# Attention head slots laid out by halves of the keys: 64-row products in pairs, the weighted sums one step later, fewer doubled maxima

## What was changed

- The key slots are laid out by halves: a head has a slot of 512 columns, with keys 0 to 511 at partitions 0 to 63 and keys 512 to 1023 at partitions 64 to 127. A query slot holds the head's rows twice, at 0 and at 64, and has no zeros. Every product of peaks and scores is then over 64 rows or fewer (48, 51, 8 or 11).
- A step takes the scores of one half from one side and a peak product of the other half from the other side, next to each other, and then once more with the sides exchanged. The two parities of a step are now two pairs of heads on opposite halves of the keys.
- The weighted sums run one step later, between the two pairs, into bank 6 or 7 by group; probabilities are kept four steps deep.
- Steps with two peaks: 3 and not 8. So the last peak comes at step 49 and not 44; the steps beside the loop (gather, projection, router) move later. The turn of maxima follows the last peak by `TURN_AFTER` steps or stands at `8*g - TURN_BEFORE`, whichever is earlier, as before.
- TensorE fills 12 slots and not 10 (4 of queries and not 2). The convolution heads are loaded by 16 DMAs a group and not 8. GpSimd no longer clears the query slots.
- The 32 products of line 1304 are gone.

```diff
-SLOTS = [("k", 0, 0), ("q", 0, 0), ("k", 1, 0), ("k", 0, 1), ("k", 1, 1),
-         ("q", 0, 1), ("k", 0, 2), ("k", 1, 2), ("k", 0, 3), ("k", 1, 3)]
+SLOTS = [("q", 0), ("k", 0), ("k", 1), ("q", 1), ("k", 2), ("k", 3), ("q", 2), ("k", 4), ("k", 5), ("q", 3), ("k", 6), ("k", 7)]
-TWO_PEAKS = (0, 1, 3, 7, 12, 17, 22, 27)
+TWO_PEAKS = (0, 1, 3)
 TURN_AFTER, TURN_BEFORE = 3, 4
+KEEP_AFTER = 2
...
+        def rows_of(a, half, extra=PARTS):
+            return slice(HALF * half, HALF * half + m_row(a) + extra)
+        def half_of(s, par):
+            return s // BT ^ par
+        def key_tile(s, par):
+            return BT * half_of(s, par) + s % BT
...
+            def peak_half(n, bank, half):
+                _, a, _, h, qt = peak_of(n)
+                rows = rows_of(a, half, 0)
+                return mm(ps[:, bank + half, :], qslot[a][rows, h, tile(qt)], kslot[a][rows, h, :], start=True, stop=True)
...
-                for pair in range(GH // 2):
-                    h = GH * (g % GROUPS) + 2 * pair + par
-                    ins = mm(ps[:, score_bank(n), pair * OWN:(pair + 1) * OWN], kslot[a][:, h // 2, tile(s)],
-                             qslot[a][:, own_slot(h), :], start=True, stop=True)
+                rows = rows_of(a, half_of(s, par))
+                for m in range(GH // 2):
+                    h = GH * (g % GROUPS) + 2 * par + m
+                    ins = mm(ps[:, score_bank(n), m * OWN:(m + 1) * OWN], kslot[a][rows, h, tile(s % BT)],
+                             qslot[a][rows, h, :], start=True, stop=True)
...
+            for t in range(KT * ALL_G):
+                g, s = divmod(t + 1, KT)
+                peak = RING_STEPS[t][0] if RING_STEPS[t] and RING_STEPS[t][0][0] == "peak" else None
+                if peak:
+                    bank = peak_start(peak[1])
+                if g < ALL_G:
+                    key_scores(g, s, 0)
+                if peak:
+                    peak_half(peak[1], bank, half_of(s, 1))
+                if t:
+                    sums(*divmod(t - 1, KT))
+                if g < ALL_G:
+                    key_scores(g, s, 1)
+                if peak:
+                    peak_half(peak[1], bank, half_of(s, 0)).then_inc(S["ring_full"], 1)
+                for item in RING_STEPS[t][1 if peak else 0:]:
+                    ring_work(*item)
+                for step in beside.get(t, ()):
+                    step()
+            sums(ALL_G - 1, KT - 1)
...
-            for i in range(6):
-                beside_the_end(64 * (i % 2), MROW + PARTS, i % 2)
-            for i in range(2):
-                beside_the_end(0, P, i)
...
-                if 2 <= step:
-                    act.wait_ge(S["av_steps"], step - 1 if a == 0 else max(step - 3, min(step - 1, KT * GROUPS)))
+                if step >= 4:
+                    act.wait_ge(S["av_steps"], step - 3)
...
+                for side in range(2):
+                    at = HALF * side + m_row(g // GROUPS)
+                    h = GH * (g % GROUPS)
+                    sp.dma_start(qslot[g // GROUPS][at:at + PARTS, h:h + GH, :].rearrange("p k (m q) -> p (k m) q", q=P),
+                                 m_t[:, g % 2, :]).then_inc(m_loaded[g % 2], 16)
```

More of the change, by code:

```diff
@@ L49 @@
 VW = 32
-THREE_BANKS = 2 * 49
-UP_AT = (52, 54, 57, 60)
+THREE_BANKS = 2 * 55
+UP_AT = (54, 56, 58, 60)
 EPS0, EPS1 = 1e-5, 1e-6
@@ L264, in build @@
         eps1 = sb("eps1", [P, 1])[:, :]
-        kslot = [sb(f"kslot{a}", [P, PAIRS, SEQ], BF16) for a in range(2)]
+        kslot = [sb(f"kslot{a}", [P, HEADS, BLK], BF16) for a in range(2)]
         qslot = [sb("qslot0", [P, HEADS, OWN], BF16)[:, :, :],
@@ L378, in probs_of @@
             if a == 0:
-                return qk2[:, step % 2, at:at + width]
+                return (qk2, qk)[step % 4 // 2][:, step % 2, at:at + width]
             return flat(qk2).bitcast(BF16)[:, step % 4 * GH * OWN + at:step % 4 * GH * OWN + at + width]
@@ L759, in expert_bias @@
                 dve.wait_ge(S["acc_ready"], 1)
[L761 to L764, removed]
+            beside = {44: (lambda: heads_out(0),), 47: (expert_norm,), 49: (expert_normed,), 51: (keep_out1,),
+                      53: (route_start,), 55: (route_probs, lambda: route_best(3, 4)),
+                      56: (lambda: route_best(5, 6), route_difference), 58: (route_gates,), 59: (keep_gates,),
+                      61: (expert_bias,)}
             def ring_work(kind, n):
@@ L1050, in fill_slots @@
                         pe.wait_ge(landed["sel_k"], 16)
-                        pe.wait_ge(S["k_parts_kept"], s + 1)
+                        pe.wait_ge(S["k_parts_kept"], 2)
                         for part in range(PARTS):
-                            at = (part * FILLED + u) * P
-                            ins = mm(ps[:, bank, :], sel_k[:, at:at + P], k_parts[:, part, blk(s)], start=part == 0,
-                                     stop=part == PARTS - 1)
+                            at = (part * FILLED + n // 2) * P + n % 2 * HALF
+                            for side in range(2):
+                                ins = mm(ps[HALF * side:HALF * (side + 1), bank, :], sel_k[:, at:at + HALF],
+                                         k_parts[:, part, blk(side)], start=part == 0, stop=part == PARTS - 1)
                     else:
@@ L1060, in fill_slots @@
                             for part in range(PARTS):
-                                at = (part * FILLED + 2 * u + m) * P
-                                ins = mm(ps[:, bank, m * OWN:(m + 1) * OWN], sel_q[:, at:at + P], q_parts[:, part, :],
-                                         start=part == 0, stop=part == PARTS - 1)
+                                at = (part * FILLED + n) * P + m * HALF
+                                for side in range(2):
+                                    ins = mm(ps[HALF * side:HALF * (side + 1), bank, m * OWN:(m + 1) * OWN],
+                                             sel_q[:, at:at + HALF], q_parts[:, part, :], start=part == 0, stop=part == PARTS - 1)
                     ins.then_inc(S["slots_ready"], 1)
@@ L1114, in ring_bank, with peak_start, peak_scores @@
                 return 2 * (at % 2)
-            def peak_scores(n):
-                g, a, _, h, qt = peak_of(n)
-                if n % (2 * GH) == 0:
+            def peak_start(n):
+                g, a, m, h, _ = peak_of(n)
+                if a == 0 and h < BY_PE:
+                    pe.wait_ge(S["slots_kept"], slots_before(n))
+                elif m == 0:
                     if a:
-                        pe.wait_ge(slots_loaded[g % GROUPS], 16 * 2 * GH)
-                    elif g < len(SLOTS_OF):
-                        pe.wait_ge(S["slots_kept"], SLOTS_OF[g])
+                        pe.wait_ge(slots_loaded[g % GROUPS], 16 * 4 * GH)
                     else:
                         pe.wait_ge(p_loaded, 16 * 4)
[L1126 to L1131, removed]
+                return ring_bank()
+            def peak_half(n, bank, half):
+                _, a, _, h, qt = peak_of(n)
+                rows = rows_of(a, half, 0)
+                return mm(ps[:, bank + half, :], qslot[a][rows, h, tile(qt)], kslot[a][rows, h, :], start=True, stop=True)
+            def peak_scores(n):
+                bank = peak_start(n)
+                for half in range(2):
+                    ins = peak_half(n, bank, half)
                 ins.then_inc(S["ring_full"], 1)
@@ L1158, in sums @@
                 a, step = g // GROUPS, KT * g + s
-                if s == 0 and g:
-                    pe.wait_ge(S["o_kept"], g)
+                if s == 0 and g == 1:
+                    pe.wait_ge(S["bq_kept"], 1)
+                if s == 0 and g >= 2:
+                    pe.wait_ge(S["o_kept"], g if g > GROUPS else g - 1)
                 if s == 0 and g % GROUPS == 0:
@@ L1164, in sums @@
                 for i in range(GH):
-                    ins = mm(ps[VW * i:VW * (i + 1), 7, 0:OWN], va[a][:, s, GH * (g % GROUPS) + i, :],
-                             probs_of(a, step, (i % 2) * 2 * OWN + (i // 2) * OWN, OWN), start=s == 0, stop=s == KT - 1)
+                    ins = mm(sums_bank(g)[VW * i:VW * (i + 1), :], va[a][:, key_tile(s, i // 2), GH * (g % GROUPS) + i, :],
+                             probs_of(a, step, i * OWN, OWN), start=s == 0, stop=s == KT - 1)
                 ins.then_inc(S["av_steps"], 1)
@@ L1207, in gated_bias @@
                 ins.then_inc(S["bias_psum"], 1)
-            steps = ((36, lambda: gather(0)), (39, lambda: project(0, "o", "wo_ready")),
-                     (49, turn_out1), (51, route), (58, turn_gates), (60, gated_bias),
+            steps = ((38, lambda: gather(0)), (46, lambda: project(0, "o", "wo_ready")),
+                     (51, turn_out1), (53, route), (59, turn_gates), (61, gated_bias),
                      *((UP_AT[n], lambda n=n: up(n // FC, n % FC // 2, (n % 2,))) for n in range(len(UP_AT))))
@@ L1582, in exps @@
```

(23 more changed lines are left out.)

87 lines of the change are left out of this document (33 added, 54 removed).

## The program it belongs to

```python
x = L0_attn_x                                  # (2, 1024, 128), float32
xn = _layernorm(x)
x = x + _L0_attn_ref(xn, ...) + _L0_ffn_ref(xn, ...)   # one head of 128, then gated FFN
xn = _layernorm(x)
x = x + _L1_attn_ref(xn, ...) + _L1_ffn_ref(xn, ...)

# _L1_ffn_ref, attention in float32, 16 heads of 8, then top 2 of 8 experts
scores = einsum('bhqd,bhkd->bhqk', q, k) / sqrt(8)
ctx = einsum('bhqk,bhkd->bhqd', softmax(scores), v)
out1 = _layernorm(x + ctx @ Wo + bo)
h = gelu(out1 * msk @ We1[e] + be1[e]); acc = acc + (h @ We2[e] + be2[e]) * gate   # e = 0..7
return _layernorm(out1 + acc)

# _L1_attn_ref: a width-3 convolution along the sequence, then 16 heads of 8 in bfloat16
qkv = (xs @ qkv_w.T).reshape(b, s, 3, d)
scores = einsum('bhqd,bhkd->bhqk', q, k) / scale
o = einsum('bhqk,bhkd->bhqd', softmax(scores), v)
```

## Baseline

| what | value |
|---|---|
| time, median of three runs | 301.48 us |
| profiled execution, slowest core | 301.5 us, span 299.7 us |
| spans of the eight cores | 298.8 to 299.7 us, granted TensorE clock 1.00 on all |
| PE, DVE, ACT busy in the span | 283.4, 192.4, 190.7 us |
| peak scores, L1130 | 128 products of 512 columns |
| scores for the exponentials, L1152 | 256 products of 256 columns |
| weighted sums, L1165, float32 and bfloat16 | 256 and 128 instructions |
| maxima, L672, DVE | 64, mean 1221 ns |
| exponentials, L1581, ACT | 128, mean 600 ns |
| chain that ended last | PE 66%, DVE 18%, ACT 11% |

### Profiler output for the unedited kernel

How to read it: one execution, slowest core, us unless ns; L and a number is a source line. 1 busy time by engine, 2 the same in 40 slices (tenths; PEclk the granted TensorE clock), 3 DMA queues, 4 the chain that set the end, 5 groups by cost and what they waited for, 6 DMA issues and landing times.

```text
span 299.7 us, 4767 instructions; the slowest of 8 cores (298.8 to 299.7 us)
## 1 busy us (share of the span) xinstructions
PE 283.4 (95%) x1752; PEld 160.9 (54%) x1752; DVE 192.4 (64%) x360; ACT 190.7 (64%) x353; POOL 57.7 (19%) x96
## 2 busy tenths in 40 slices
PE   7999999989999999899879999999999899989998
PEld 2455554537455556597635534343344444459994
DVE  3967994989605302336997798887889983514215
ACT  2489875776625537516476376676779699985442
POOL 0093060030003504101041838110110110000000
DMA  6993301000001000000126651029100000000000
GB/s 136 329 291 28 121 1 52 0 0 2 0 0 45 10 0 0 3 0 0 31 78 125 149 167 52 9 25 273 20 1 4 2 1 1 2 0 2 0 3 18
DMA packets 13495, 14.85 MB, mean 50 GB/s; under 512 B 5400, under 2 KB 10016, under 8 KB 13088
## 3 DMA queue, kind: packets, MB, share of 16 engines
q1 hardware_dynamic: 13472, 14.55, 18.6%
HBM read 13.06 MB, written 1.44 MB: 48 GB/s over the span
## 4 chain that ended last, share of the span: by engine, by line
PE 66%; DVE 18%; ACT 11%; issue 3%; DMA 1%; POOL 0%; ACTq 0%; DVEq 0%; POOLq 0%
PE ps L842 12%; DVE neg_m L672 8%; PE ps L1130 7%; PE ps L1152 6%; ACT qk L1581 6%; PE ps L1165 6%; PE ps L1227 5%; PE ps L832 5%; PE ps L1285 5%; PE ps L855 5%; PE ps L983 3%; PE ps L961 3%; PE ps L918 2%; PE ps L973 1%; DMA big<-in_L_attn_x 1%
## 5 line engine op out<-in xcount | busy, mean ns | idle before, releaser
L1581 ACT ACTIVATE qk<-ps 128x512 f32<-128x512 f32 (+1 forms) x128 | 73.5, 600 | 20.3 <-PE ps L1152 19.6
L672 DVE TENSOR_REDUCE neg_m<-ps 128x1 f32<-128x1024 f32 x64 | 76.0, 1221 | 11.0 <-PE ps L1130 10.6
L842 PE MATMUL ps<-we,wf 128*128 128x512 f32 x128 | 57.1, 594 | 0.0
L842 PEld LDWEIGHTS ps<-we,wf 128*128 128x128 f32 x128 | 23.5, 190 | 25.3 <-issue 24.9
L1329 ACT ACT_TABLE_LOAD x23 | 29.5, 1283 | 1.1 <-PEq L1917 0.7
L1152 PE MATMUL ps<-qslot,kslot 128*128 128x256 bf16 x128 | 24.4, 275 | 0.0
L1152 PE MATMUL ps<-qk,kslot 128*128 128x256 bf16 x128 | 23.0, 275 | 0.4
L1152 PEld LDWEIGHTS ps<-qslot,kslot 128*128 128x128 bf16 x128 | 10.1, 97 | 20.0 <-ACT qk L1581 9.9
L1130 PE MATMUL ps<-kslot,qslot 128*128 128x512 bf16 x64 | 19.1, 380 | 1.6 <-ACT kslot L1521 0.9
L1165 PE MATMUL ps<-qk,wf 128*32 128x256 f32 x256 | 20.5, 391 | 0.0
L1617 ACT ACTIVATE qk<-ps,cols 128x256 f32<-128x256 f32 x32 | 12.8, 473 | 11.8 <-PE ps L1227 11.7
(11 more groups left out here) (242 smaller groups left out, 451.2 us busy)
## 6 DMA issues: line engine op xcount, KB each, us to landing
we<-in_L_ffn_We SPq DMA_DIRECT2D x2, 1024.0 KB, 7.1
wf<-in_wf SPq DMA_DIRECT2D x1, 1280.0 KB, 17.5
rot<-in_rot SPq DMA_DIRECT2D x1, 1024.0 KB, 12.2
wf<-in_wf SPq DMA_DIRECT2D x1, 1024.0 KB, 14.9
w<-in_w SPq DMA_DIRECT2D x1, 960.0 KB, 9.6
kp_dram<-big SPq DMA_DIRECT2D x12, 64.0 KB
kslot<-kp_dram SPq DMA_DIRECT2D x2, 384.0 KB, 5.7
w<-in_w SPq DMA_DIRECT2D x1, 580.0 KB, 19.1
```

The costliest lines, as they stand in the source:

```text
L672: v.tensor_reduce(neg_m[:, g % 2, at:at + 1], pair, AX.X, ALU.max, negate=True).then_inc(S["ring_free"], 1)
L842: ins = mm(ps[:, bank, :], wf[:, at:at + P], src[:, blk(fc)], start=fc == 0, stop=fc == FC - 1)
L1581: fn(probs_of(a, step, par * 2 * OWN, 2 * OWN), ps[:, score_bank(n), :], ACT.Exp, scale=HEAD_SCALE[a]).then_inc(S["probs_done"], 1)
```

## On the chip

Change in run time: +16.5%.

The kernel after takes 350.93 us (median of 4 runs, 350.48 to 353.18) beside 301.6 us for the kernel before: a ratio of 1.165, 95% interval 1.160 to 1.170. It is slower by 49 us. The prediction was 294.0 us. The profiled execution of the kernel after took 353.2 us.

A forecast was written before the change was run, and what follows sets the result against it. TensorE was taken to set the float32 half's pace, then all three engines together at about 1.25 us a step. Gains 9.6 + 4 less costs 6 and 1, near 7 us, gave 294.0 us, range 288.5 to 299.5 (8 in 10).

The forecast's parts named there:

- Peaks and scores overlap on opposite sides, a step falls from 1.55 to about 1.25 us.: Float32 steps: 0.98 us of peaks and scores fall to about 0.5, row changes cost 0.1 to 0.2.
- Over 32 steps 9.6 us, and 4 more from fewer two-peak steps.: First 32 steps: 0.3 us saved in each, plus about 4 us from five fewer two-peak steps waiting for VectorE.
- The later 32 steps gain nothing.: Last 32 loop steps: already at 1.2 to 1.3 us each, so no gain was expected.
- The turned maxima come late, about 1 us for each of seven groups.: Maxima at 8g-4, two shorter steps before scores need them, loads over 3 us: some 6 us net lost.
- The last peaks beside the gather and two more slots cost about 1 us.: Last peaks run beside the gather and two more slots are filled: together about 1 us lost.
- The sum itself: Whole kernel: 9.6 + 4 - 6 - 1, near 7 us gained, with 294.0 us predicted.
- less something: Whole kernel: an unsized deduction from the gain of near 7 us, for engines in lockstep.
- The removed last products are off the path.: Last products removed by the change: off the path of the output, with no gain counted.
- The strongest way to the other side, 304 us,: 64-row products gain little between full-row sums, steps stay near 1.5 us, maxima waits add; any slowdown over 0.2% had chance 0.10.

The follow-up runs named there:

- run 12: Not a run number: 12 counts float32 steps. That run: changed kernel, 128 rows everywhere, eight two-peak steps and steps beside the loop put back; 321.1 us, 1.064.

## Afterwards

### Why the prediction was wrong

The change made the kernel slower by 49.3 us (301.6 to 350.9), where 294 us was forecast. Two causes of like size are shown. The first was not in the sum at all, and of the second only a part, the waits for the loads of the maxima.

**Products of few rows: 21.5 us.** With all of the change in place but every peak and score over 128 rows (the scores proper are left out there, as each product then adds two halves of the keys), the kernel took 329.4 us, 21.5 less. The kernel before with nothing changed but 8 and 11 rows for the bfloat16 heads took 323.0 us, 21.3 more. In that run TensorE's granted clock fell from 1.00 to 0.50 (1.2 GHz) at 220 us, while TensorE was busy 15.84 of the 16 us before, and stayed there for some 70 us; a step took 1.54 us before the edit, 1.75 with few rows at the full clock, and 3.05 at 0.50. So most of the cost of few rows there is the clock. In the changed kernel the clock is 0.50 from 176 to 193 us and from 214 to 315 us. The forecast took every duration at the clock of the trace before. It had no term for a clock that falls when products use fewer rows. How it falls, by the idle rows themselves or by the changes between kinds of product, is not settled; with 33 rows in place of 48, and the same kinds, the clock of the cores was 0.83 to 0.87 and not 0.87 to 0.89, which speaks for the rows.

**The new order and slots: 27.6 us.** With 128 rows everywhere and the clock near 1.00 the changed kernel is still 27.6 us above before. With the eight two-peak steps and the steps beside the loop back at their places it is 19.4 us above, at a clock of 1.00. The wait of a peak for free banks moved ahead of the scores of its step, so that each turn and each second peak holds up scores, exponentials and sums: behind one turn TensorE stood for 1.16 us and ScalarE for 1.39 us. In that run 12 float32 steps, with a turn or a second peak, took 3.03 to 3.10 us each, where the long steps of before took 1.8 to 2.4, while the plain ones took 1.54 to 1.56 in both; this makes 12.5 of the 19.4 us. That the place of the wait does it is read from the traces; no run moved it back. The other 8.3 us came with the fewer doubled maxima, net of 6 us that the doubled ones themselves cost in this order: the last maxima and the last split stood before the norm ahead of the experts.

Point by point:

- *"Peaks and scores overlap on opposite sides, a step falls from 1.55 to about 1.25 us."* Right for plain steps at the full clock: 1.23 us from sums to sums with 48- and 51-row products, which start 0.01 us apart. The step that failed is its extension to all 32 float32 steps. From step 18 the peaks belong to the bfloat16 heads and have 8 rows; beside 51 rows they don't overlap. There a step took 1.84 us at the full clock and 3.16 at 0.50, and steps 18 to 32 took 43.4 us and not 23.5. With 48 rows for these heads they took 31.9 us, still at a clock that is partly 0.50.
- *"Over 32 steps 9.6 us, and 4 more from fewer two-peak steps."* Steps 4 to 18, the only float32 steps with pairs of one kind behind the first ones, and mostly at the full clock, gained 1.2 us. Most steps there took 1.2 to 1.6 us, but a turn still took 2.6. Fewer doubled maxima did help here: with the eight two-peak steps back, over 128 rows, steps 4 to 18 took 6 us more. In steps 0 to 4, still with two peaks, 7.5 us became 12.2.
- *"The later 32 steps gain nothing."* They lost 19 us. With 128 rows everywhere, at a clock near 1.00, they still lost 11, most of it by the norm ahead of the experts (steps 44 to 52 took 15.6 us and not 8.8). The other 8 go with the rows: at 0.50 TensorE, and not ScalarE, sets the step, and steps 52 to 63 took 19.6 us with few rows, 15.1 with 128 (before: 13.4).
- *"The turned maxima come late, about 1 us for each of seven groups."* The direction was right for one group; the price and the number of groups were not: the changed kernel's chain of waits between 171 and 300 us shows one such load and not seven, with 0.74 us of issue and 1.88 us from its end to the landing; with 48 and 51 rows one beside the experts' weights took 3.88 us. The loads of the convolution heads, now sixteen for a group and not eight, go out one by one, 0.47 us apart, ahead of those weights. The weights go out at 211.0 us and not 198.7, and the loads of maxima at 214.9 us come right behind them.
- *"The last peaks beside the gather and two more slots cost about 1 us."* Too small: steps 44 to 52 took 16.5 us where before took 8.8, and the first sums began 3.5 us later. It failed in looking at VectorE's time and not at what stands in its queue ahead of a norm that TensorE waits for.
- *The sum itself* gives 6.6 us, so 294.9 us, and "less something" for the lockstep would raise that; the stated 294.0 lies a little on the other side of it. Beside a miss of 57 us this is nothing.
- *"The removed last products are off the path."* Nothing contradicts it; with 128 rows everywhere the time from the last sums to the end is 33.4 us as before, without them. In the changed kernel it is 39.2 us, at a granted clock of 0.81 from 322 us on. The Trainium skill, page "TensorE: Matmul & The Clock Gate", section "Seeing it yourself", names a clock of 13 of 16 pulses, 81.2%, that a limiter sets for a whole die. The value agrees. The whole die doesn't: in the same window of their own times cores 4 and 5 were at 0.81, and cores 6 and 7 of that die at 0.99 and 1.00. What brought it on is not shown by any run here.
- *The strongest way to the other side, 304 us,* took a step near 1.5 us with waits added. It named neither the clock nor the peaks of 8 rows, and lay 47 us too low.

What stays open: what makes up the 6.3 us ahead of the first sums in the run over 128 rows with the doubled maxima put back. A part belongs to that run and not to the change, as the changed kernel lost 3.5 us there: it also makes its early peaks over 128 rows, one after the other, and clears the query slots as before. Nor was it tried what the pairs would bring with the old order inside the step.

### What to carry to other kernels

Rows of zeros cost a product that runs alone no time here (two of 512 columns took 0.43 us over 128 rows and 0.54 over 8, beside 128-row ones, at the full clock), and cutting them off the kernel before cost 21 us, mostly through the granted clock: before making TensorE's products narrower, look whether the kernel depends on the full clock, and look at the granted clock first when it got slower. Pair only products of one kind: 48 beside 51 rows overlap, 8 beside 51 and 128 beside 51 don't, so follow which heads are in flight at once. And when work is reordered in an engine's queue, ask what each wait now stands in front of: a wait for a free buffer ahead of a whole step holds up everything behind it. Here such a step went from about 2.0 to 3.0 us.

### What was not expected of the hardware

- In the kernel before with 8 and 11 rows for the bfloat16 heads the granted clock was 0.50 with TensorE busy 68.2 of 69 us; the same products over 128 rows of mostly zeros ran at 1.00. In the changed kernel over 128 rows, with the doubled maxima put back, it was 1.00 with TensorE busy only 108.9 of 129 us.
- In the other direction, in the changed kernel with 48 and 51 rows, 156 added products of 128 rows raised the clock from 0.87 to about 0.96, and the time from 337.8 to 351.7 us.
- At the full clock a 51-row product of 256 columns and a 48-row one of 512 in the other half start 0.01 us apart. When 51 and 8 rows alternate, a pair of 51-row products of 256 columns, or one 8-row product of 512, stands alone for 0.32 us at the full clock and 0.54 at 0.50.
- A granted clock of 0.81, between the two levels, was seen on the slowest core of the changed kernel during the experts, 25 us with TensorE busy 24.65, and on one more core of its die, but not on the other two.
